# Two attention layers and their FFN: layer A's values in fp32, norm scales, layer B's bias and masks applied otherwise, and the front's weight loads

**Profile.** How to read it: one execution, slowest core, us unless ns; L and a number is a source line. 1 busy time by engine, 2 the same in 40 slices (tenths; PEclk the granted TensorE clock), 3 DMA queues, 4 the chain that set the end, 5 groups by cost and what they waited for, 6 DMA issues and landing times.

```text
span 170.4 us, 3225 instructions; the slowest of 8 cores (167.1 to 170.4 us)
## 1 busy us (share of the span) xinstructions
PE 154.0 (90%) x1210; PEld 102.2 (60%) x1210; DVE 81.1 (48%) x182; ACT 64.3 (38%) x134; POOL 57.7 (34%) x127
## 2 busy tenths in 40 slices
PE   6784999994999999799779998999999999999892
PEld 2233444763566687577468767999965456753470
DVE  2123067888977895131557682033256640133151
ACT  3314428442134466466142324222201437630410
POOL 2207587880522398900254036120024330001300
PEclk9997688886788888888866887688888888888887
DMA  4999994567409888500000000037450000000001
GB/s 116 142 341 303 295 372 146 146 167 208 133 18 327 200 257 273 188 4 0 0 4 0 0 0 0 0 87 197 117 157 5 3 1 7 4 0 4 0 0 62
DMA packets 10743, 18.25 MB, mean 107 GB/s; under 512 B 1860, under 2 KB 7492, under 8 KB 10309
## 3 DMA queue, kind: packets, MB, share of 16 engines
q1 hardware_dynamic: 8850, 12.68, 25.9%
q10 hardware_dynamic: 1878, 5.37, 10.5%
HBM read 12.20 MB, written 0.26 MB: 73 GB/s over the span
## 4 chain that ended last, share of the span: by engine, by line
PE 81%; DMA 9%; issue 3%; ACT 2%; SPq 1%; DVE 1%; POOL 1%
PE ps_pool L674 16%; PE ps_pool L665 11%; PE ps_pool L711 9%; PE ps_pool L742 7%; PE ps_pool L656 7%; PE ps_pv L795 6%; PE ps_pool L769 6%; DMA x<-tokens 5%; PE ps_pool L746 5%; DMA qt_a<-nmt 4%; PE ps_pool L861 4%; PE ps_pool L772 3%; PE ps_pool L838 3%; PE ps_pool L685 2%; PE ps_pool L856 2%
## 5 line engine op out<-in xcount | busy, mean ns | idle before, releaser
L1126 DVE TENSOR_REDUCE pm<-ps_pool 128x2 f32<-128x512 f32 (+1 forms) x36 | 24.2, 689 | 9.1 <-PE ps_pool L746 8.4
L975 ACT ACTIVATE pt<-ps_pool 128x512 f32<-128x512 f32 x36 | 20.6, 597 | 12.1 <-PE ps_pool L772 11.7
L1004 POOL TENSOR_SCALAR ln_rstd<-ln_means 128x1 f32<-128x1 f32 x7 | 2.4, 344 | 48.4 <-DVE ln_means L1072 48.4
L665 PE MATMUL ps_pool<-w_qkv,xt 128*128 128x512 f32 x32 | 18.1, 721 | 0.7 <-ACT xt L879 0.7
L711 PE MATMUL ps_pool<-xt,w_qkv 128*128 128x128 f32 x96 | 14.8, 328 | 0.8 <-ACT xt L879 0.8
L711 PEld LDWEIGHTS ps_pool<-xt,w_qkv 128*128 128x128 f32 x96 | 14.2, 239 | 1.2 <-issue 1.0
L1035 POOL CAST nms<-pm 128x8 bf16<-128x8 f32 (+1 forms) x16 | 3.1, 196 | 33.8 <-DVE pm L1126 31.8
L742 PE MATMUL ps_pool<-kt_a,qt_a 112*128 112x128 bf16 (+1 forms) x64 | 11.1, 288 | 3.1 <-issue 2.6
L861 PE MATMUL ps_pool<-idle 128*128 128x512 bf16 x37 | 12.4, 488 | 1.3 <-POOL idle L1058 1.3
L795 PE MATMUL ps_pv<-pt,v 128*17 128x128 f32 (+1 forms) x384 | 13.4, 272 | 0.0
L746 PE MATMUL ps_pool<-masks 128*128 128x256 bf16 (+1 forms) x36 | 13.2, 365 | 0.0
(11 more groups left out here) (125 smaller groups left out, 306.5 us busy)
## 6 DMA issues: line engine op xcount, KB each, us to landing
w_qkv<-wqkv ACTq DMA_DIRECT2D x6, 512.0 KB, 6.3
w_qkv<-wqkv SPq DMA_DIRECT2D x2, 1024.0 KB, 11.9
kt_a<-pieces_t SPq DMA_DIRECT2D x12, 128.0 KB, 2.3
qt_a<-pieces_t SPq DMA_DIRECT2D x12, 128.0 KB, 2.4
kt_b<-pieces_t SPq DMA_DIRECT2D x12, 128.0 KB, 2.4
w_qkv<-wqkv SPq DMA_DIRECT2D x4, 256.0 KB, 5.9
w_out<-wout SPq DMA_DIRECT2D x1, 1024.0 KB, 15.4
w_base<-wbase ACTq DMA_DIRECT2D x2, 512.0 KB, 4.3
```

Of the source, the lines that this page charges most:

```text
L665: ins = pe.matmul(bank(*unit), a[:, c, :], w[:, c, :], start=c == 0, stop=c == KC - 1)
L975: nc.scalar.activation(pt[:, k % PT_RING, :], bank("st", l, t, n), ACT.Exp, scale=HD ** -0.5).then_inc(S["exp"], 1)
L1126: nc.vector.tensor_reduce(pm[:, unit_no[(l, t)], columns * n:columns * (n + 1)], bank("s", l, t, n).rearrange("p (j k) -> p j k", j=column ...
```

**Starting point.**

| what | value |
|---|---|
| time, median of 3 runs | 172.12 us (171.85 to 173.89) |
| the profiled execution's own time | 172.28 us |
| span of the slowest core (of 8: 167.1 to 170.4) | 170.4 us |
| PE busy (keep-warm matmuls included) | 154.0 us, 90% |
| DVE, ACT, POOL busy | 81.1, 64.3, 57.7 us |
| PE's share of the chain that ended last | 81% |
| keep-warm matmuls L861, 37 of them | 12.4 us |
| mean granted TensorE clock, slowest core | 0.801 |
| DMA: bytes in all; HBM read | 18.25 MB; 12.20 MB |

**Task.**

```python
x = x + attn_a(layernorm(x))     # 32 heads of 16, q/k/v clipped, q and k layer-normed (weight, bias), ALiBi, causal over 256
x = x + ffn(layernorm(x))
x = x + attn_b(layernorm(x))     # 32 heads of 16, biases on q, k, v and out, causal over 256, no ALiBi
x = x + ffn(layernorm(x))

def layernorm(x):                # no weight, no bias
    return (x - mean(x)) / sqrt(var(x) + 1e-5)

def ffn(x):                      # 512 -> 512, and 8 low-rank experts of rank 16, the top 2 of them weighted
    result = x @ W_base.T + b_base
    top_p, top_i = top_k(softmax(x @ W_gate.T), 2)
    w = one_hot(top_i) * (top_p / sum(top_p))
    return result + ((x @ A.T) * w) @ B          # scaling is 1
```

**Change tried.**

- Layer A's V product is one fp32 matmul per block and no longer split; its weights' and activations' cuts (`v_a`, `xt_h`, `xt_l` of layer A) go.
- A norm is now `(x - mean) * rstd` on VectorE; GpSimd makes only the power (one instruction of three), VectorE adds epsilon. Before, ScalarE applied `x * rstd + (-mean * rstd)`. The second norm only subtracts the mean ahead of the FFN; its rstd is applied to the exponent's argument and to the FFN's sum.
- `lift` moves from VectorE to ScalarE; `h_out` goes, routing reads PSUM; the FFN's matmuls that need `x2t_l` stand behind the others (`ffn_rest`).
- Layer B's q and k bias: one bf16 matmul per unit in place of 8 fp32 records; the bias is cut on GpSimd (`bias_pieces`).
- Layer B's mask outside the diagonal block comes from two more rows in `kt_b`, `qt_b`; the mask matmul covers 64 keys for each half of the partitions, not 128.
- P times V takes its PSUM bank from the pool, two at most; `ps_pv` goes, and the pool has 8 banks.
- All loads are issued on the sync queue. Those of the FFN's base, gate, low and bias rows come without a wait, those of layer B after the last `peak_rows` of layer A. The first K weights are laid out as four contiguous blocks.
- The last keep-warm stretch is 1.8 us by its constant and was 3.2; assumed lengths and shifts are new, so the order of work is too.

```diff
-WARM_START, WARM_LAST, WARM_TAIL = 3.0, 0.44, 3.2
+WARM_START, WARM_LAST, WARM_TAIL = 3.0, 0.44, 1.8
...
-LATER_PARTS = [("wb", 0), ("wb", 1)] + [(n, i) for n in (K, 2, Q) for i in range(2)] + [("rows", K), ("wo", 0), ("wo", 1)]
+FRONT_PARTS = [("wg", 0, 0.28), ("tri", 0, 0.03), ("wb", 0, 0.26), ("wb", 1, 0.26), ("wb", 2, 0.26), ("wb", 3, 0.26), ("row_a", 0, 0.26), ("wl", 0, 0.26),
+                 ("bias", 0, 0.07), ("pick", 0, 0.07)]
+FRONT_COUNT = len(FRONT_PARTS)
+LATER_PARTS = FRONT_PARTS + [(K, 0, 1.05), ("row_b", 0, 0.52), (2, 0, 1.05), (Q, 0, 1.05), ("rows", 0, 0.1), ("wo", 0, 1.05)]
...
-POOL_BANKS = 7
-MOST = {"s": 2, "st": 2, "products": 2, "turns": 2}
+POOL_BANKS = 8
+MOST = {"s": 2, "st": 2, "products": 2, "turns": 2, "pv": 2}
...
+            def load(n):
+
+                name, c, _ = LATER_PARTS[n]
+                if n == FRONT_COUNT:
+                    for g in range(GROUPS):
+                        sp.wait_ge(peak_in[g], 16 * 2)
...
+                elif name == "wb":
+                    sp.dma_start(w_base[:, c], wbase[c]).then_inc(wb_in[c], 16)
...
             def qk_bias(l, t, u):
 
                 wait_bank_free(pe, ("qk", l, t, u))
-                pe.wait_ge(F["bias_row_in"], 16)
-                pe.wait_ge(F["one_ready"], 1)
-                for c in range(KC):
-                    pe.matmul(bank("qk", l, t, u)[:, c * P:(c + 1) * P], bias_row[:, u, c * P:(c + 1) * P], one[:, :], start=c == 0, stop=False,
-                              skip_group_check=True)
+                pe.wait_ge(*done("bias_pieces"))
+                pe.wait_ge(F["pick_in"], 16)
+                pe.matmul(bank("qk", l, t, u), bias_p[:, u, :], pick[:, :], start=True, stop=False, skip_group_check=True)
...
             def vv(l, t, c):
...
-                name = "v_a" if l == A else "v_b"
-                pe.wait_ge(*done("w_low", name, c))
-                split_product(("vv", l, t), xt_h[:, t], xt_l[:, t], name, c)
+                if l == A:
+                    token_product(("vv", l, t), xt[:, t], w_qkv[:, A, 2], c)
+                    return
+                pe.wait_ge(*done("w_low", "v_b", c))
+                split_product(("vv", l, t), xt_h[:, t], xt_l[:, t], "v_b", c)
...
-                pe.matmul(dst[:, :, keys - P:], eye, mask_s[l][t].rearrange("p (j k) -> p j k", j=1).broadcast_to([P, columns, P]),
-                          start=False, stop=True, skip_group_check=True).then_inc(S["s"], 1)
+                if l == A:
+                    ins = pe.matmul(dst[:, :, keys - P:], eye, mask_s[t].rearrange("p (j k) -> p j k", j=1).broadcast_to([P, columns, P]),
+                                    start=False, stop=True, skip_group_check=True)
+                else:
+                    mask = mask_s[t][:, own(t)].rearrange("p (j k) -> p j k", j=1).broadcast_to([P, columns, OWN])
+                    at_ = keys - P + own(t).start
+                    for side in range(0, P, OWN):
+                        ins = pe.matmul(dst[side:side + OWN, :, at_:at_ + OWN], eye[:, own(t)], mask,
+                                        start=False, stop=True, skip_group_check=True, tile_position=(0, side))
+                ins.then_inc(S["s"], 1)
...
-            def scales(name, u, t, kind, n):
-
-                m, r = means[name], rstd[name]
-                nc.gpsimd.tensor_scalar(r[:, u, t, 0:1], m[:, u, t, 1:2], LN_EPS, None, ALU.add).then_inc(F[f"{name}_eps"], 1)
-                pool.wait_ge(F[f"{name}_eps"], n)
-                nc.gpsimd.tensor_tensor(r[:, u, t, 1:2], r[:, u, t, 0:1], neg_half[:, :], ALU.pow).then_inc(F[f"{name}_root"], 1)
-                pool.wait_ge(F[f"{name}_root"], n)
-                nc.gpsimd.tensor_scalar(r[:, u, t, 2:3], m[:, u, t, 0:1], r[:, u, t, 1:2], -1.0, ALU.mult, ALU.mult)\
-                    .then_inc(S[kind], 1)
+            def power(name, u, t, kind):
+
+                nc.gpsimd.tensor_tensor(rstd[name][:, u, t, :], spread_of[name][:, u, t, :], neg_half[:, :], ALU.pow).then_inc(S[kind], 1)
...
             def ln2_stats(l, t):
                 dve.wait_ge(*done("wo_out", l, t))
-                norm_stats("ln2", residual(l, t), 0, t, "ln2_stats", number[("ln2_stats", l, t)])
+                norm_stats("ln2", residual(l, t), 0, t, number[("ln2_stats", l, t)]).then_inc(F["ln2_eps"], 1)
+                nc.vector.tensor_scalar(xn[:, t, :], residual(l, t), means["ln2"][:, 0, t, 0:1], None, ALU.subtract).then_inc(S["ln2_stats"], 1)
...
             def ffn_out(l, t):
                 dve.wait_ge(*done("ffn_low", l, t))
                 dve.wait_ge(*done("x2_plus", l, t))
-                nc.vector.tensor_tensor(residual(l, t), bank("ffn", l, t), residual(l, t), ALU.add).then_inc(S["ffn_out"], 1)
+                dve.wait_ge(*done("ln2_power", l, t))
+                nc.vector.scalar_tensor_tensor(residual(l, t), bank("ffn", l, t), rstd["ln2"][:, 0, t, :], residual(l, t), ALU.mult, ALU.add)\
+                    .then_inc(S["ffn_out"], 1)
```

More of the change, by code:

```diff
@@ L92, in add @@
         steps[(kind, *at)] = (engine, length, after, take, give, landing)
[L94 to L97, removed]
+    for n, (name, at, length) in enumerate(FRONT):
+        add("in", (name, at), "queue", length, [("in", *FRONT[n - 1][:2])] if n else [])
     unit_of_exp = {}
@@ L135, in work @@
                 if l == B:
-                    add("qk_bias", k, "PE", 0.9, [("ffn_low", A, t)], take="products")
+                    add("qk_bias", k, "PE", 0.22, [("ffn_low", A, t), ("bias_pieces",), ("load", LOAD_OF["pick"])], take="products")
                 for c in range(KC):
-                    first = [("xt_copy", l, t), ("in", "w", u)] if l == A else [("xt_copy", l, t), ("load", LOAD_OF[u]), ("qk_bias", *k)]
+                    if l == B:
+                        first = [("xt_copy", l, t), ("load", LOAD_OF[u]), ("qk_bias", *k)]
+                    elif u == Q:
+                        first = [("xt_copy", l, t), ("in", "wq", 0)]
+                    else:
+                        first = [("xt_copy", l, t), ("in", "wk", 0)]
@@ L139, in work @@
                     if k == (B, LATE, Q):
                         first.append(("xt_copy", B, EARLY))
-                    add("qk", (*k, c), "PE", 0.86, first if c == 0 else [("qk", *k, c - 1)], take="products" if l == A and c == 0 else None)
+                    add("qk", (*k, c), "PE", 0.86, first if c == 0 else [("qk", *k, c - 1)] + ([("in", "wk", c)] if (l, u) == (A, K) else []), take="products" if l == A and c == 0 else None)
                 last = ("qk", *k, KC - 1)
                 if l == A:
-                    add("qk_out", k, "DVE", 1.55, [last], give="products")
@@ L145, in work @@
-                    add("qk_power", k, "POOL", 1.15, [("qk_out", *k)])
-                    add("qk_norm", k, "ACT", 0.72, [("qk_power", *k)])
+                    add("qk_out", k, "DVE", 1.8, [last], give="products")
+                    add("qk_power", k, "POOL", 0.6, [("qk_out", *k)])
+                    add("qk_norm", k, "DVE", 0.45, [("qk_power", *k)])
                     add("turn", k, "PE", 0.43, [("qk_norm", *k)], take="turns")
-                    add("lift", k, "DVE", 1.28, [("turn", *k)], give="turns")
+                    add("lift", k, "ACT", 1.12, [("turn", *k)], give="turns")
@@ L156, in work @@
                 for i, made in enumerate(("piece_high", "piece_mid", "piece_low")):
-                    add("spread", (*k, i), "SP", 0.1, [(made, *k)], landing=2.1)
+                    add("spread", (*k, i), "SP", 0.6 * PIECES[u].count(i), [(made, *k)], landing=2.1)
             for c in range(KC):
-                add("vv", (l, t, c), "PE", 0.65, [("xt_low", l, t) if c == 0 else ("vv", l, t, c - 1), ("w_low", "v_a" if l == A else "v_b", c)],
+                first = [("xt_copy", l, t), ("in", "wv", 0)] if l == A else [("xt_low", l, t)]
@@ L160, in work @@
+                add("vv", (l, t, c), "PE", 0.86 if l == A else 0.65, (first if c == 0 else [("vv", l, t, c - 1)]) + ([("w_low", "v_b", c)] if l == B else []),
                     take="products" if c == 0 else None)
@@ L163, in work @@
             for n in range(banks_of(l, t)):
-                landed = [("spread", l, i, K, 2) for i in range(t + 1)] + [("spread", *queries_of(l, t), Q, 2), ("in", "rows", A) if l == A else ("load", LOAD_OF["rows"])]
-                add("s", (l, t, n), "PE", (0.43 if t == EARLY else 0.33) * (1 if l == A else 1.5), landed, take="s")
-                add("s_max", (l, t, n), "DVE", 0.61, [("s", l, t, n)], give="s")
+                landed = [("spread", l, i, K, 2) for i in range(t + 1)] + [("spread", *queries_of(l, t), Q, 2), ("in", "rows", 0) if l == A else ("load", LOAD_OF["rows"])]
+                add("s", (l, t, n), "PE", (0.45 if t == EARLY else 0.34) * (1 if l == A else 1.1), landed, take="s")
+                add("s_max", (l, t, n), "DVE", 0.68, [("s", l, t, n)], give="s")
                 g = n * per // GH
@@ L234 @@
```

(109 more changed lines are left out.)

406 lines of the change are left out of this document (192 added, 214 removed), and 19 rows, old and new, of the table SHIFT.

**Effect.** Slower: a run takes 1.0% more time than it did.

The changed kernel takes 173.72 us (median of 20 runs, 171.83 to 174.84) where the kernel before takes 172.15 us (170.39 to 174.42) beside it: ratio 1.0103, 95% interval 1.0055 to 1.015. It is 1% slower, 1.6 us. I had forecast 165.6 us.

The account below looks back on a forecast made before the run. TensorE was taken to bound the kernel, so its removed work and few waits counted. Layer A's V added 2.1 us; the savings brought the sum to -7.5 us, taken as -6.5 us: 165.6 us, range 162 to 169.5 us.

Parts of the forecast that it names:

- Layer A's V in fp32 costs 2.1 us: Layer A's V product, just ahead of the first scores: fp32 in place of split records adds 2.1 us over 8 blocks.
- Two of the 2.62 us ahead of the first scores go: TensorE's 2.62 us wait at layer A's first scores: V fills it and q and k norms are shorter, -2 us.
- the way to the other side: Slower case: FFN weights queued ahead of q and k spreads delay first scores some 3 us; about 173 us.
- Layer B's bias saves 3 us, its masks 1 us: Layer B: 24 bias records become three matmuls, -3 us; 12 of 36 mask matmuls halve, about -1 us.
- The last norm saves 1.5 us: Last keep-warm stretch, 3.94 us, during the second norm: without ScalarE's pass and GpSimd on that path, 1.5 us less.
- The routing saves 0.5 us: Last keep-warm stretch, ahead of the last FFN: shorter routing takes off 0.5 us more.
- The first norm gives 0.5 us: Front of the kernel: the first norm was counted as 0.5 us less.
- The 1.1 us wait for the peak rows goes: Wait for the peak rows: loads leave ScalarE's queue, so its 1.1 us goes.
- The new order loses some of it: I take 6.5 us and not 7.5: Whole kernel: freed time turns into waits of other engines, so the -7.5 us sum was taken as -6.5 us.

**Why the prediction was wrong.**

The forecast was a gain of 6.5 us, to 165.6 us; the change lost 1.6 us (ratio 1.0103). The main cause is the new order of loads and cuts. Layer B's V weights, asked for behind layer A's last peak rows, are cut during the routing of layer A's FFN. GpSimd's subtractions hold up VectorE's small comparisons there (0.22 us became 0.83 to 1.30 us), TensorE waits 3.8 us and then runs at a granted clock of 0.50. With only those cuts moved away the kernel took 166.52 us beside 171.58 us for the kernel before (ratio 0.9705), 7.2 us less than the changed one. The second cause is the loads in front: with the ten of them issued behind the spreads of q and k as well, and the cuts that read them moved too, it took 162.45 us. So with another order the change gains 9 us, and the order that it had spent about 11. Not all of the 9 us are the change's own: some 0.8 MB of those loads stood ahead of the spreads in the kernel before too, and what it would gain by moving them was not tried.

Step by step:

- *Layer A's V in fp32 costs 2.1 us.* The size holds: eight records took 4.38 us where twelve of the split product had taken 3.15 us for four blocks. But I let it fill a wait; three of its eight blocks were done behind the first scores, and the wait stayed.
- *Two of the 2.62 us ahead of the first scores go.* This step failed, with the wrong sign: the wait grew to 4.79 us, while the early tile's pieces of q were ready 10.7 us before the scores started. With the ten loads behind the spreads the wait was gone. The prediction named these loads as the way to the other side, gave them 3 us and a time of 173 us, and then summed without them. The 3 us were about right: with the loads moved behind the spreads the kernel took 169.76 us, and 172.89 us with only the same cuts moved. That 173 us is also what was measured is luck, as that sum has none of the 7 us that the cuts in the routing cost, and leaves out savings that came.
- *Layer B's bias saves 3 us, its masks 1 us.* Both as sized: the bias, 2.35 + 1.27 us in the chain, is now three records of 0.26 us, 2.8 us less; the masks, 13.2 us busy, are 12.0 us.
- *The last norm saves 1.5 us.* It saved 1.6 us. *The routing saves 0.5 us* at the end: from the transposes to the start of the final sum it went from 8.1 to 7.9 us, 0.2 us. In the middle of the kernel the same routing cost 3.8 us of waiting; I had counted it only at the end, where GpSimd is quiet.
- *The first norm gives 0.5 us.* It was more. The first product started at 7.84 us and not at 8.67, and layer A's queries and keys were done 2.0 us earlier. The kernel before waited 2.55 us for the late tile's norm, until 14.92 us, and then ran at a granted clock of 0.63 and 0.64 from 15 to 21 us; the changed one waited 2.19 us for the weights of q, until 13.73 us, and ran at 0.81. How much of it is the norm's was not tried.
- *The 1.1 us wait for the peak rows goes.* It is 1.5 us, though no load of layer B is on ScalarE's queue any more: those rows come through a GpSimd cut, a transpose, a copy and a DMA. With layer B's cuts and the ten loads moved it is 3.0 us.
- *The new order loses some of it: I take 6.5 us and not 7.5.* This is the step that failed most. I gave 1 us to everything that a new order can do, without asking which cut lands beside which work. In its place the runs showed one cut, beside one chain of small steps, at 7 us. Rows that would have warned of it stand in the trace of the kernel before: one comparison there, beside GpSimd's 1.29 us addition of a row, took 1.28 us, and the same one of the next tile, with GpSimd quiet, 0.22 us:

```profile
90.95 1.29 POOL L1055 TENSOR_TENSOR x<-x,row 128x512 f32<-128x512 f32 x1 [0.93 <-ACT xn L876]
91.04 1.28 DVE L1196 TENSOR_TENSOR ahead<-ahead,tri 128x64 f32<-128x64 f32 x1
...
96.55 0.22 DVE L1196 TENSOR_TENSOR ahead<-ahead,tri 128x64 f32<-128x64 f32 x1
```

That one operation with two inputs from SBUF waits for GpSimd is what the Trainium skill says ("SBUF — State Buffer", section "Who interferes with whom"): a VectorE instruction with two SBUF inputs contends with a GpSimd instruction that reads SBUF, and whichever comes second is blocked for the whole of the first. The traces agree: the comparison of 0.22 us took up to 1.30 us beside a subtraction of 1.3 us, and 0.22 us again with the subtractions moved. On the queue, the Trainium skill ("DMA: Bandwidth & Descriptors", section "Queues, rings and completion order") has the descriptors of a queue consumed in ring order on each DMA engine; by that order the short spreads wait for the long loads asked for ahead of them. The runs agree with it and do not prove it: with the V cuts moved in both, the scores start at 38.70 us with the ten loads ahead of the spreads and at 34.40 us with them, and the cuts that read them, behind; but the DMA engines were also full to 36 us in the first of these, and no run tells the one from the other.

**What to carry to other kernels.**

When a change moves a load, follow it to the work that it releases, and look at what that work will stand beside: here the cuts of one weight matrix cost 7 us where VectorE makes small steps of a chain that TensorE waits for, and nothing that shows behind layer B's norms (from layer B's first product to the final sum the kernel took 57.9 us with and without them there). Put loads that nobody needs soon behind the short transfers that somebody waits for. And price an idle gap of TensorE with the slower clock behind it: here 3.5 us less of waiting came with 2.7 us of faster records, and the kernel gained 7.2 us.

**What the runs showed of the hardware.**

- A VectorE operation of 64 elements per partition can take six times its length. Its delay is set by the GpSimd operation that it meets and not by its own size; a reduction and a subtraction of 8 elements per partition from PSUM started at 98.39 and 98.59 us in the changed kernel, during the same GpSimd subtraction, and took 0.16 and 0.23 us, as elsewhere. It is not only the comparisons: layer B's norm, `(x - mean) * rstd` over 512 elements on VectorE, took 1.48 us beside such a subtraction and 0.55 us without.
- The granted clock went to pairs of cores. In the profiled execution of the changed kernel:

```profile
core 0: 168.6 us, clock 0.801
core 1: 169.4 us, clock 0.793
core 2: 157.6 us, clock 0.957
core 3: 157.9 us, clock 0.929
```

  Cores 2 and 3 finish 11 us before cores 0 and 1 of the same die, with the same work; cores 4 and 5 stood at 0.94 and took 159 us, cores 6 and 7 at 0.79 and took 170 us. It also happens with the kernel before. Since the metric is the slowest core, and in every run here some cores stood at 0.78 to 0.83, none of it reaches the time. What decides which pair gets which clock was not tried.
